# Splitting the weighted sum of an attention step into two halves around the second scores

**Profile.** The page is one execution under the profiler, slowest core; times in us unless marked ns, Lnnn a source line. Parts: engine busy times, 40 slices in busy tenths (PEclk is TensorE's granted clock), DMA queues, the critical chain, the costliest instruction groups (busy, mean ns, idle before and its releaser), DMA issues.

```text
span 3940.6 us, 74415 instructions
## 1 busy us (share of the span) xinstructions
PE 3570.1 (91%) x28810; PEld 1427.7 (36%) x28810; DVE 3180.1 (81%) x6057; ACT 2706.7 (69%) x3714; POOL 829.0 (21%) x1696
## 2 busy tenths in 40 slices
PE   6999998898899999989889999998988999998888
PEld 3565222222466522222256652222225664222222
DVE  3798989886389898988638989898853998988984
ACT  3444888888444488888844458888884445888887
POOL 5554000000355400000045530000004553000000
PEclk9999999999999999999999999999999999999999
DMA  1000000000000000000000000000000000000000
GB/s 49 15 15 23 1 12 1 12 6 1 13 15 14 23 1 12 1 12 6 1 14 15 14 22 1 12 1 12 6 1 16 14 14 17 1 12 1 12 6 6
DMA packets 43402, 42.33 MB, mean 11 GB/s; under 512 B 8112, under 2 KB 42800, under 8 KB 43056
## 3 DMA queue, kind: packets, MB, share of 16 engines
q1 hardware_dynamic: 43056, 37.57, 3.0%
HBM read 20.78 MB, written 16.78 MB: 10 GB/s over the span
## 4 chain that ended last, share of the span: by engine, by line
PE 65%; ACT 19%; DVE 9%; issue 4%; POOL 3%; ACTq 0%; POOLq 0%; DVEq 0%
PE bank L1668 17%; ACT am L833 15%; PE bank L1500 13%; DVE mx L1064 7%; PE bank L1658 5%; PE bank L1268 3%; PE bank L1420 3%; PE bank L1432 2%; PE bank L1410 2%; PE bank L1489 2%; PE bank L1320 2%; PE bank L1336 2%; PE bank L1340 2%; PE bank L1713 1%; PE bank L1255 1%
## 5 line engine op out<-in xcount | busy, mean ns | idle before, releaser
L1064 DVE TENSOR_REDUCE mx<-bank 128x1 f32<-128x512 f32 (+1 forms) x4096 | 2569.6, 684 | 185.6 <-PE bank L1500 174.0
L833 ACT ACTIVATE am<-bank 128x1024 f32<-128x1024 f32 x2048 | 1961.7, 1025 | 380.7 <-PE bank L1658 372.1
L1668 PE MATMUL bank<-am,v 128*32 128x512 f32 x8192 | 1095.3, 607 | 4.2 <-ACT am L833 2.3
L1500 PE MATMUL bank<-k,q 48*128 48x512 f16 (+1 forms) x6400 | 763.4, 306 | 138.6 <-DVE mx L1064 131.6
L1658 PE MATMUL bank<-q,k 50*128 50x512 f16 x4096 | 693.0, 380 | 113.1 <-ACT am L833 86.2
L1500 PEld LDWEIGHTS bank<-k,q 48*128 48x128 f16 x6400 | 243.8, 94 | 1074.9 <-DVE mx L1064 932.0
L589 POOL TENSOR_TENSOR qrows<-mmax,per_unit 128x8 f16<-128x8 f32 x128 | 29.6, 231 | 2237.1 <-DVE mmax L1072 2237.1
L1658 PEld LDWEIGHTS bank<-q,k 50*128 50x128 f16 x4096 | 199.2, 94 | 462.1 <-ACT am L833 356.8
L1668 PEld LDWEIGHTS bank<-am,v 128*32 128x32 f32 x8192 | 162.6, 108 | 297.8 <-issue 280.7
L655 ACT ACTIVATE am<-bank 128x512 f32<-128x512 f32 x128 | 69.5, 594 | 215.0 <-PE bank L1320 215.0
L492 POOL TENSOR_TENSOR am<-am,causal 128x512 f32<-128x512 f32 x128 | 159.8, 1271 | 235.2 <-ACT am L655 235.2
(11 more groups left out here) (179 smaller groups left out, 3691.1 us busy)
## 6 DMA issues: line engine op xcount, KB each, us to landing
xin<-in_L_attn_x_dram SPq DMA_DIRECT2D x64, 128.0 KB, 2.2
xres_dram<-xn2T SPq DMA_DIRECT2D x64, 128.0 KB, 1.7
yt<-xres_dram SPq DMA_DIRECT2D x16, 512.0 KB, 3.8
out_dram<-yt SPq DMA_DIRECT2D x16, 512.0 KB, 2.9
wqkv<-in_L_attn_W_qkv_dram SPq DMA_DIRECT2D x1, 768.0 KB, 5.6
wu<-in_L_ffn_Wu_dram SPq DMA_DIRECT2D x2, 256.0 KB, 4.8
wve<-in_L_ffn_Wv_dram SPq DMA_DIRECT2D x2, 256.0 KB, 5.2
woe<-in_L_ffn_Wo_dram SPq DMA_DIRECT2D x1, 512.0 KB, 5.4
```

The source lines that it names most:

```text
L833: a.activation(probs[step % PROBS_RING][:, 2 * pair:2 * pair + 2, :], score_banks(entry), ACT.Exp, scale=HD ** -0.5).then_inc(s["s_read"], 1)
L1064: v.reduce_max(mx[pu % MAX_RING][:, side, r:r + rows, column:column + 1] if rows == 1 else mx[pu % MAX_RING][:, side, r:r + rows, column], ...
L1500: last = mm(banks_of_sides[side][:, i * wide:(i + 1) * wide], q1[half, jj, at:at + P], k1[half, jj // 2, key:key + wide], start=True, stop ...
L1668: last = mm(banks[HB * h:HB * (h + 1), O_BANK, :], v1[:, kc, grp % KV, :], probs[step % PROBS_RING][:, h, :], start=kc == 0, stop=kc == KC ...
```

**Old kernel.**

| | before |
|---|---|
| median of 3 runs | 3941.07 us |
| profiled execution, time | 3942.52 us |
| its span | 3940.6 us |
| PE busy (TensorE matmul) | 3570.1 us, 91% |
| DVE busy (VectorE) | 3180.1 us, 81% |
| ACT busy (ScalarE) | 2706.7 us, 69% |
| chain that ended last: PE, ACT, DVE | 65%, 19%, 9% |
| chain, by line: L1668 weighted sum, L833 exponential, L1500 maxima, L1064 reduction | 17%, 15%, 13%, 7% |

**Computes.**

```python
x  = x + linear_attention(layernorm(x)) + ternary_linear(layernorm(x))      # layer 0
xn = layernorm(x)
# layer 1: 16 query heads of 16 values, 4 key/value heads, no causal mask
q, k, v = xn @ Wq + bq, xn @ Wk + bk, xn @ Wv + bv
attn = softmax(einsum('bghnd,bhsd->bghns', q, k) / 4)
out  = einsum('bghns,bhsd->bghnd', attn, v) @ Wo + bo
x = x + out + top2_of_8_experts(xn)
```

**Patch.** The weighted sum of a step is cut into two halves of 256 queries, each over all four heads; the first comes between the first and the second scores, the other after the second scores. Only the first half starts the accumulation of a group, and only the second signals. The pairs of maxima keep their steps, but stand at one of four places of a step, by the fraction of their evenly spaced position: before the first scores, after them, after the first half, after the second scores. Of three steps the first holds pairs at the first and fourth place, the second at the second and fourth, the third at the third place.

```diff
+PLACES = (0.1, 0.3, 0.5)
+def places():
+    found = {}
+    for m in range(MTILES):
+        at = m * FILLED / MTILES
+        found.setdefault((int(at), sum(at % 1 >= one for one in PLACES)), []).append(m)
+    return found
+MAXIMA_AT = places()
+def maxima_at(step, place):
+    return MAXIMA_AT.get((step, place), [])
 def tiles_of_step(step):
-    def upto_step(n):
-        return min(MTILES, -(-MTILES * n // FILLED))
-    return range(upto_step(step), upto_step(step + 1))
+    return [m for place in range(4) for m in maxima_at(step, place)]
...
-                def weighted(step):
+                def weighted(step, part):
                     grp, kc = divmod(step, KC)
-                    pe.wait_ge(s["s_read"], s_entry(b, "pair", step, 1) + (1 + S_RING))
+                    some = slice(part * QB // 2, (part + 1) * QB // 2)
+                    if part == 0:
+                        pe.wait_ge(s["s_read"], s_entry(b, "pair", step, 1) + (1 + S_RING))
                     if kc == 0:
                         pe.wait_ge(s["osb1"], b * GROUPS + grp + 1)
                     for h in range(G):
-                        last = mm(banks[HB * h:HB * (h + 1), O_BANK, :], v1[:, kc, grp % KV, :], probs[step % PROBS_RING][:, h, :],
-                                  start=kc == 0, stop=kc == KC - 1, skip_group_check=True)
-                    last.then_inc(s["av"], 1)
+                        last = mm(banks[HB * h:HB * (h + 1), O_BANK, some], v1[:, kc, grp % KV, :], probs[step % PROBS_RING][:, h, some],
+                                  start=kc == 0 and part == 0, stop=kc == KC - 1, skip_group_check=True)
+                    if part == 1:
+                        last.then_inc(s["av"], 1)
...
-                    tiles = tiles_of_step(step)
-                    for m in tiles[:1]:
+                    for m in maxima_at(step, 0):
                         maxima(m)
-                    for pair in range(2):
-                        scores(step, pair)
-                    for m in tiles[1:]:
+                    scores(step, 0)
+                    for m in maxima_at(step, 1):
                         maxima(m)
                     if step >= 1:
-                        weighted(step - 1)
+                        weighted(step - 1, 0)
+                    for m in maxima_at(step, 2):
+                        maxima(m)
+                    scores(step, 1)
+                    for m in maxima_at(step, 3):
+                        maxima(m)
+                    if step >= 1:
+                        weighted(step - 1, 1)
...
-                weighted(STEPS - 1)
+                for part in range(2):
+                    weighted(STEPS - 1, part)
```

**After the run.** About level: a run takes 0.3% less time than it did.

The changed kernel takes 3930.01 us (median of 17 runs, 3923.32 to 3933.82), the kernel before 3941.07 us (17 runs, 3935.58 to 3946.78): a ratio of 0.997, 95% interval 0.9963 to 0.9978. It is faster by 11 us (0.3%), where 34 us were forecast.

A forecast was written before the change was run, and what follows sets the result against it. It took a ring from the second exponential through the first half to bound the loop: 6.52 us per three steps, 0.14 us saving kept over 316 threes, 44 us less, 10 us back: 3907 us, 3850 to 3970 in 8 of 10 cases.

The forecast's parts named there:

- 34 us were forecast: Whole kernel: 44 us less in steps with maxima, about 10 us back in the last steps, giving 3907 us.
- no engine is full: Three loop steps before the change: 6.73 us, against VectorE's reductions at 6.27 us and six exponentials at 5.65 us.
- the wait for ScalarE alone: TensorE in three loop steps before the change: 0.34 us waiting for ScalarE, which runs dry behind the 0.99 us weighted sum.
- a half for 0.55 us: One half of the weighted sum on TensorE: two 256-column f32 matmuls, 0.48 us, plus an estimated switch.
- a ring: Each changed step: exponential 0.94 us, 0.12 us until TensorE starts, half 0.55 us, 0.48 us to the next exponential; 2.09 us.
- the loss in those steps: The 4 x 19 last steps, without maxima: from 1.88 us towards 2.09 us, up to 16 us back, say 10 us.
- the sum for three steps with maxima: Loop steps with maxima: three at 2.09 us plus about 0.25 us for one pair of maxima, 6.52 us.
- VectorE's 6.27 us: Ten reductions of row maxima on VectorE in three loop steps, taken to stay below the 6.52 us forecast.
- uneven arrival: Maxima not arriving exactly evenly in three steps: the saving cut from 0.21 us to 0.14 us.
- hidden only in part: TensorE gains a second, half-sized weighted sum per step, whose cost is only partly hidden; no total given.
- The way in which the time was to end on the other side: A half costs 0.62 us through matmul fill, three steps take 6.8 us, kernel 3980 us; chance of slower 0.28.

**Why the time fell by a third of what was forecast.**

The main cause: the change traded waiting for work. Three steps of the loop went from 6.73 us to 6.67 us. Before, about 5.7 us of that were TensorE's own (an estimate: 3 x 1.53 us for steps without maxima and 5 x 0.22 us for pairs of maxima) and 1.0 us was waiting for ScalarE and VectorE. After, 6.44 us are TensorE's own, measured with every exponential and every reduction of the loop taken over half of its columns, and 0.23 us is waiting. The order removed 0.8 us of waits, and the split gave 0.75 us of it back as TensorE work: 0.25 us a step, measured in steps where TensorE waits for nobody (1.78 us with halves, 1.53 us with the whole sum). Nearly all of the 0.25 us is the second visit to the weighted sum, not the smaller matmuls: directly behind each other, two halves take 1.07 us, as long as one whole sum. Over the four batches the steps with maxima gained 22 us, the 18 steps at the end of each loop lost 12 us, and the kernel came from 3941.07 to 3930.01 us.

The 1.0 us of waiting before lay in two places, about equal in the steps shown. Beside the wait for ScalarE, the kernel before has one for VectorE (L1658 scores, L1500 maxima):

```profile
641.57 0.60 PE L1658 MATMUL bank<-q,k 50*128 50x512 f16 x4
...
642.52 0.39 PE L1500 MATMUL bank<-k,q 48*128 48x512 f16 x2 [0.35 <-DVE mx L1064]
...
645.81 0.38 PE L1658 MATMUL bank<-q,k 50*128 50x512 f16 x2
...
646.54 0.39 PE L1658 MATMUL bank<-q,k 50*128 50x512 f16 x2 [0.34 <-ACT am L833]
```

Two pairs of scores and then maxima take 0.44 us from start to start where nobody waits; here it is 0.95 us, so that about 0.5 us is for VectorE. The other 0.5 us is for ScalarE: the second scores at 646.54 start 0.73 us behind the first (645.81) instead of 0.22 us.

Point by point:

- The prediction said that no engine is full before the change and that waiting fills the loop; on TensorE it named the wait for ScalarE alone, which runs dry behind the whole weighted sum. That waiting fills the loop held: with exponentials and reductions halved the old order fell from 3939.66 to 3717.79 us, and in the changed kernel the chain's share on ScalarE fell from 19% to 7%. That it is ScalarE alone did not: in the steps shown TensorE lost as much to VectorE.
- It took a half for 0.55 us, including the switch to what follows. It is 0.57 us: near enough. The Trainium skill, "TensorEngine Tiling (Array Packing)", section "Instruction Overhead", says that every matmul carries a fixed overhead. The traces show next to none of it here, since 16 matmuls of 256 columns directly behind each other take 1.07 us, as 8 of 512 columns do.
- It set up a ring (second exponential, first half, second scores, next exponential) of 2.09 us a step. In the steps without maxima, where nothing else interferes, the step is 2.08 us, and TensorE waits there for the exponential, 0.23 us a step. The ring was right there, and with it the loss in those steps: 10 us forecast, 12 us measured.
- The step that failed is the sum for three steps with maxima, which took this ring for what sets their length. It put 6.52 us for the ring, compared it with VectorE's 6.27 us, and kept 0.07 us for uneven arrival: 6.59 us, so 0.14 us saved. Measured is 6.67 us, 0.07 us saved (22 us instead of 44 us). What sets the length is TensorE's own program, 6.44 us: the prediction said that TensorE gets more work, "hidden only in part", and never added that program up. On top of it come 0.22 us in which maxima wait for VectorE, where 0.07 us had been kept for uneven arrival. Halving the exponentials alone, which shortens the ring, left 6.65 us, so the ring does not hold these steps. Halving the reductions alone gave 6.59 us: the waits for VectorE were gone, and in their place two first halves in three steps waited 0.08 to 0.09 us for the second exponential. Both together gave 6.44 us.
- VectorE is waited for although its ten reductions take only 6.20 us, because the pairs, even by their count, are uneven in time: in the changed kernel they start 1.17, 1.35, 1.17, 1.19 and 1.78 us apart (640.80 to 647.46), while VectorE needs 1.24 us for each. It falls behind at the short distances and idles 0.47 us at the long one.
- The way in which the time was to end on the other side, halves of 0.62 us, did not occur.
- What the prediction did not ask is which part carries the gain. Neither does alone. With the sum left whole and the maxima at the new places the kernel took 3991.85 us (1.28% slower than before), because two pairs of maxima stood 1.2 us apart in TensorE's program with a 0.56 us wait for VectorE in it. With the halves and the old places it took 4039.36 us (2.5% slower): it pays the same 0.75 us in three steps for the split, and still waits for VectorE, because only a half of 0.57 us was left between the second pair of one step and the first of the next, while VectorE needs about 1.25 us for a pair. The whole sum had been the spacer between pairs; once it is cut, the pairs have to move too.

Open is whether other places for the pairs would remove the last 0.22 us; no run tried any.

**What to carry to other kernels.**

When an in-order engine waits, price a reordering by three sums side by side: the new ring of waits, the other engines' work, and the in-order engine's own program with the split counted in; where they come within a few per cent of each other, expect more than the largest of them (here 6.44, an estimated 6.52 and 6.20 us, and 6.67 us measured). Count a split by the extra turns that it makes between kinds of work, not only by the size of its parts. A large block in the program may also be the spacing that lets another engine keep up: if it is cut, move what relied on it in the same change, and expect each part alone to be slower. Steps in which the waits did not exist pay for the split and get nothing, so count them apart.

**What the runs showed of the hardware.**

A weighted sum of four heads side by side (128x32 weights, 512 columns, float32) takes 0.99 us to the next start, one of 256 columns 0.57 us, when scores or maxima follow; two of 256 columns directly behind each other take 1.07 us, as one of 512 columns does. Turning from scores or maxima to it costs 0.31 us from start to start, against 0.22 us between scores and maxima: about 0.1 us for each turn, which the old order paid once a step and the new one pays twice.
